# Attention with layer norm and an fp8 product on eight cores: another order of PE's work, a split front, and the last group divided by query tile

## The chip, the cores and the metric

The kernel runs on the 8 cores of one Trainium2 chip. Each core computes 256 query rows against the 1024 keys of its batch, without talking to the others. The metric is the device time of the slowest core in microseconds.

## What is computed

```python
xn = layernorm(x)                                   # x: (2, 1024, 128) f32
Q, K, V = heads(xn @ WQ), heads(xn @ WK), heads(xn @ WV)     # 16 heads of 8
score = Q @ K.T / sqrt(8) + causal mask;  score -= max(score);  p = exp(score)
attn = (p / p.sum()) @ V @ WO
ffn = dequant(fp8(bf16(xn) / s_in) @ fp8(kernel / s_k)) + bias    # bf16
out = x + attn + ffn
```

## The kernel before

**Tiling.** A core takes every fourth row of its batch: two query tiles (QT) and eight key tiles (KT) of 128 rows. Heads go in four groups (NG) of four (J). Queries are cut in eight strips of 32 rows, of which each needs only the keys up to itself.

**Two passes over scores.** The first pass finds the row maxima: ten score banks per group (`A_BANKS`, called A g.i below), each of one or two strips against up to four key tiles, written into one of three PSUM banks in a ring (`ps_a`, A_RING). VectorE (DVE) takes a bank's maximum (`take_max`, L582 and L578) and frees it; `join_max` and two more steps cut the maxima in three bf16 parts. A *turn* (T, `turn_max`) on TensorE (PE) transposes them and adds queries, into a bank of the same ring; ScalarE (ACT) writes it to `qz` for the groups 0 to 2, DVE for group 3. The second pass has five *steps* per group: *scores* (S, L792 and L798) in one of two pairs of PSUM banks, ACT's exp into `probs` (L498), *values* (V, L811), which sum into `ps_out`, one bank. After a group's last step ACT copies `ps_out` to `raw` (`take_out`, L491), PE transposes it back (*turn out*, O, L770) and DVE takes the reciprocal of the sums (L634) and multiplies (L637). D is the fp8 product.

**Front.** x is normalised in two lots: queries and the first half of the keys, then the second half (DVE, one tile on GpSimd, POOL). PE transposes (`turn_x`), ACT copies to `xnT`, PE projects (`project`, L674), ACT copies to `qk` (L450). Group 0's banks read `qk` directly, with `q_first` (L562, DVE), queries masked by head, in fp32. The other groups read `kr` and `qt`: ACT (`cut_part`, L458) and POOL (L401, L405) cut queries and keys in three bf16 parts, and DMAs from SP's and ACT's queues spread them (`spread_keys`, L317). `project_v` (L682) makes the values, ACT copies them to `vr` (L462) and then loads exp's table (L486).

**Order.** Every engine runs its instructions in the order of its program. PE's is `PLAN`, which `plan()` makes from counters: STEP_AFTER says after how many banks each step comes, TURN_AFTER the same for turns. Values follow their scores two steps behind. PE waits for a ring bank by `wait_bank` (the unit three places before must be freed). DVE goes through `UNITS` (banks, turns, turn outs and D) in PLAN's order, ACT through exps, turns and `take_out`. As letters, with x for the transposes and p for the projection of the second half of the keys, v for each half of the values, PLAN of before is

```
AAxApAAAAAvAAvAATAAAASAASAASVAAAASVAATSVAASVAAVSAASVOAASVAATSVAASVAAVSDSVOTSVSVSVVSSVOSVSVVVO
```

After the last turn out PE transposes `att` (L853) and multiplies by WO (L856); DVE adds x and the fp8 part (L649) and one DMA stores.

Of the kernel before, what the change touches and what calls it, by code (L numbers as in the profile page):

```python
# [22 lines left out]
ALU = mybir.AluOpType  # L23
# [42 lines left out]
A_BANK = 4  # L66
P_RING = 4

PV_LAG = 2

STEP_AFTER = [6, 8, 10, 14, 16, 18, 20, 22, 24, 26, 28, 30, 31, 32, 32, 34, 34, 34, 34, 34]
TURN_AFTER = [2, 16, 26, 32]
DENSE_AFTER = 30

OUT_LAG = 0

# [53 lines left out]
def plan():  # L132

    ops = [("A", 0, i) for i in range(len(A_BANKS))]
    turned, steps, total, banks = 0, 0, NG * NSTEP, (NG - 1) * len(A_BANKS)
    m = 0
    while m < banks or steps < total:

        while turned < NG and m == TURN_AFTER[turned]:
            ops.append(("turn", turned))
            turned += 1
        while steps < total and m >= STEP_AFTER[steps]:
            values = [("values", steps - PV_LAG)] if steps >= PV_LAG else []
            g, k = divmod(steps - PV_LAG, NSTEP)

            ops += values + [("scores", steps)] if k == NSTEP - 1 else [("scores", steps)] + values
            if k == OUT_LAG and g > 0:
                ops.append(("turn out", g - 1))  # L150
            steps += 1
        if m == DENSE_AFTER:
            ops.append(("dense", 0))
        if m < banks:
            ops.append(("A", m // len(A_BANKS) + 1, m % len(A_BANKS)))
        m += 1
    for n in range(total - PV_LAG, total):
        ops.append(("values", n))
    return ops + [("turn out", NG - 1)]


PLAN = plan()
UNITS = [op for op in PLAN if op[0] not in ("scores", "values")]
UNIT_AT = {unit: u for u, unit in enumerate(UNITS)}

# [3 lines left out]
def layer_kernel(nc, xk, xq, w_in, wf, s_in, s_k, bias, consts_in, bits_in, out):  # L169
    ctx = ExitStack()  # L170
    with ctx:
# [3 lines left out]
        def sem(name):  # L175
            return ctx.enter_context(nc.semaphore(name))
# [56 lines left out]
        TURN_BANKS = [0, 1, 2]  # L233
        Q_BANK, K_BANKS, V_BANKS = 3, [0, 1], [7, 3]
        ps_y, ps_attT = ps[:, 0:QT, 0:D], ps[:, QT:2 * QT, 0:128]
# [21 lines left out]
        xnT_ready = sem("xnT_ready")  # L257
        projected = sem("projected")
        qk_ready = sem("qk_ready")
        v_ready = sem("v_ready")  # L260
        v_copied = sem("v_copied")
        q_first_ready = sem("q_first_ready")
        part_ready = [sem(f"part_ready{p}") for p in range(NP)]
# [11 lines left out]
        probs_free = sem("probs_free")  # L275
        out_free = sem("out_free")
        sums_ready = sem("sums_ready")
        att_ready = sem("att_ready")
# [33 lines left out]

        def spread_keys(eng, p, n):

            eng.wait_ge(part_ready[p], n + 2)
            for i in K_TERMS[p]:
                eng.dma_start(kr[i:128:8, n, :, :].rearrange("p a t -> p (a t)"), parts[:, p, CUTS[n + 1]]  # L317
                              ).then_inc(k_loaded[n], 16)
# [11 lines left out]
        def _(sp):  # L330
# [17 lines left out]
            spread_keys(sp, 2, 0)  # L348
            spread_keys(sp, 0, 1)
            spread_keys(sp, 2, 1)  # L350
# [76 lines left out]
        def _(act):  # L427
# [20 lines left out]
            def take_qk(n):  # L448
                act.wait_ge(projected, n + 1)
                act.activation(qk[:, CUTS[n]], proj(n), ACT.Copy).then_inc(qk_ready, 1)  # L450

            def cut_part(p, n):

                if p == 0:
                    act.wait_ge(qk_ready, n + 1)
                else:
                    act.wait_ge(rest_ready, n + 1)
                act.activation(parts[:, p, CUTS[n]], (qk, rest)[p][:, CUTS[n]], ACT.Copy).then_inc(part_ready[p], 1)  # L458
# [7 lines left out]
            take_xnT(0)  # L466
            take_xnT(1)
            take_std(1)
            take_qk(0)
            cut_part(0, 0)  # L470
# [7 lines left out]
            take_qk(2)  # L478
            cut_part(0, 2)
            cut_part(1, 2)  # L480
            spread_keys(act, 1, 1)
# [6 lines left out]
            def take_out(g):  # L488

                act.wait_ge(probs_free, NSTEP * (g + 1))  # L490
                act.activation(raw[:, g, :], ps_out, ACT.Copy).then_inc(out_free, 1)  # L491

# [24 lines left out]
        def _(dve):  # L517
# [38 lines left out]

            take_rstd(1)
            normalise(1, LOTS[1][0:2])
            dve.wait_ge(consts_loaded, 16)
# [3 lines left out]
            last.then_inc(q_first_ready, 1)  # L563
            normalise(1, LOTS[1][2:])

# [39 lines left out]
            for u, unit in enumerate(UNITS):  # L605
# [6 lines left out]
                if unit[0] == "turn" and g in TURN_ON_ACT:  # L612
                    continue
                dve.wait_ge(bank_ready, u + 1)
                if unit[0] == "A":
# [15 lines left out]
                else:  # L631
# [4 lines left out]
                    for t in range(QT):  # L636
                        last = dve.tensor_tensor(att[:, t, J * g:J * (g + 1), :], heads[:, t, :, 0:DK],  # L637
                                                 sums_inverse[:, g, t, :].unsqueeze(2).broadcast_to([128, J, DK]), ALU.mult)
                        if g == NG - 1:
                            last.then_inc(att_ready, 1)  # L640
                    if g < NG - 1:
                        last.then_inc(bank_free, 1)
# [9 lines left out]
        def _(pe):  # L652
# [16 lines left out]
            def project(n):  # L669

                first, tiles = CHUNKS[n]
                pe.wait_ge(w_loaded[0], 16)
                pe.wait_ge(xnT_ready, n + 1)
                pe.matmul(proj(n), w_sb[:, min(n, 1), :],  # L674
                          xnT[:, first * 128:(first + tiles) * 128], start=True, stop=True).then_inc(projected, 1)

# [32 lines left out]
            def max_scores(g, i):  # L709
# [116 lines left out]
            for op in PLAN:  # L826
                if op[0] == "A":
                    max_scores(op[1], op[2])
                    if op == ("A", 0, 1):
                        turn_x(2)  # L830
                    if op == ("A", 0, 2):
                        project(2)
                    if op == ("A", 0, SECOND_HALF + 1):
                        project_v(0)
                    if op == ("A", 0, len(A_BANKS) - 1):
                        project_v(1)
                elif op[0] == "turn":
# [85 lines left out]
```

## Time and profile before

| | us |
|---|---|
| median of 3 runs (65.99 to 66.43) | 66.04 |
| profiled execution, device time | 66.01 |
| its span on the slowest core (core 3; the others 63.2 to 64.2) | 64.4 |
| PE busy / DVE / ACT / POOL | 52.2 / 39.0 / 32.5 / 28.9 |

The span runs from the first to the last instruction of the slowest core; the device time has 1.6 us around it. Matmuls are pipelined and their ends are modelled, so PE's busy time counts some waiting. A group's line number is that of the call in the kernel, and "idle before" is what the engine spent without work ahead of an instruction.

### The profile page before, as it was taken

Reading aid. Unit: us, or ns where it says so; the run is one execution under the profiler, and the core shown is the slowest. Engines: PE = TensorE matmul, PEld = TensorE weight load, DVE = VectorE, ACT = ScalarE, POOL = GpSimd, SP = SyncE. Lnnn points to the kernel's source line nnn. Section 1 sums busy time; section 2 is a strip of 40 time slices with the busy share of each in tenths; the row PEclk is TensorE's granted clock in tenths of the full one; section 3 lists DMA queues with packets and bytes.
Section 4 is the critical chain, followed back from the end, with each engine's and each line's share of the span. In section 5 each row is a group of like instructions: output and inputs, shape, how many; then the busy total and the mean of one; then the engine's idle time right before and its main releaser. Section 6 shows DMA issues by size and latency. Waiting matters only on the chain.

```text
span 64.4 us, 2545 instructions; the slowest of 8 cores (63.2 to 64.4 us)
## 1 busy us (share of the span) xinstructions
PE 52.2 (81%) x950; PEld 27.2 (42%) x950; DVE 39.0 (61%) x117; ACT 32.5 (50%) x49; POOL 28.9 (45%) x43
## 2 busy tenths in 40 slices
PE   0999598199969995799787999798989999994530
PEld 0333062042216882348145565335456657451310
DVE  2509695967286368999699298997467700320230
ACT  0180128826433309648623669462649689982300
POOL 4996220582764878777958798800000400000000
PEclk9999999999999999999999999999999999999955
DMA  0797510047763890000000000000000000000002
GB/s 0 120 230 179 142 30 13 16 112 186 207 164 85 228 238 3 5 10 0 0 15 0 0 10 0 0 0 10 0 0 10 5 0 10 0 0 0 10 0 82
DMA packets 4460, 3.41 MB, mean 53 GB/s; under 512 B 992, under 2 KB 4192, under 8 KB 4448
## 3 DMA queue, kind: packets, MB, share of 16 engines
q1 hardware_dynamic: 3296, 2.23, 14.3%
q10 hardware_dynamic: 1152, 1.02, 5.9%
q8 instruction: 8, 0.13, 0.9%
q14 instruction: 4, 0.03, 0.2%
HBM read 1.15 MB, written 0.13 MB: 20 GB/s over the span
## 4 chain that ended last, share of the span: by engine, by line
PE 53%; DVE 22%; issue 11%; DMA 6%; ACT 2%; DVEq 1%; ACTq 0%
PE ps L735 16%; PE ps L811 14%; PE ps L792 8%; DVE half_max L582 6%; DMA xs<-xq 6%; DVE stats L529 3%; PE ps L741 2%; DVE xn L302 2%; PE ps L770 2%; PE ps L752 2%; PE ps L682 2%; PE ps L674 2%; DVE q_first L562 2%; DVE moments L535 1%; PE ps L856 1%
## 5 line engine op out<-in xcount | busy, mean ns | idle before, releaser
L582 DVE TENSOR_REDUCE half_max<-ps 128x1 f32<-128x512 f32 (+1 forms) x32 | 19.4, 648 | 5.6 <-PE ps L741 4.3
L498 ACT ACTIVATE probs<-ps 128x1024 f32<-128x1024 f32 (+1 forms) x20 | 18.2, 937 | 6.6 <-PE ps L798 6.5
L811 PE MATMUL ps<-probs,vr 128*32 128x256 f32 (+7 forms) x256 | 11.6, 293 | 0.0
L735 PE MATMUL ps<-kr,qt 64*32 64x512 bf16 (+3 forms) x144 | 8.8, 330 | 1.6 <-DVE half_max L582 1.3
L735 PE MATMUL ps<-qk,q_first 64*32 64x512 f32 (+3 forms) x96 | 7.0, 490 | 1.8 <-DVE q_first L562 1.3
L792 PE MATMUL ps<-qz,kr 64*128 64x256 bf16 (+7 forms) x128 | 7.6, 225 | 0.1
L656 PE MATMUL ps<-idle 128*128 128x512 bf16 x14 | 5.7, 591 | 1.6 <-DVE idle L518 1.6
L741 PE MATMUL ps<-bits 64*32 64x128 bf16 x128 | 5.9, 216 | 0.2 <-issue 0.2
L735 PEld LDWEIGHTS ps<-kr,qt 64*32 64x32 bf16 x144 | 3.0, 89 | 6.6 <-issue 6.3
L578 DVE TENSOR_REDUCE half_max<-ps 128x2 f32<-128x256 f32 (+1 forms) x8 | 4.2, 558 | 2.0 <-PE ps L741 1.9
L811 PEld LDWEIGHTS ps<-probs,vr 128*32 128x32 f32 x256 | 4.7, 109 | 1.7 <-issue 0.3
L401 POOL TENSOR_TENSOR rest<-qk,parts 128x512 f32<-128x512 f32 (+1 forms) x3 | 3.2, 1058 | 4.8 <-ACT parts L458 4.8
L634 DVE RECIPROCAL sums_inverse<-ps 128x8 f32<-128x8 f32 x4 | 0.8, 204 | 6.9 <-PE ps L770 6.8
L792 PEld LDWEIGHTS ps<-qz,kr 64*128 64x128 bf16 x128 | 3.2, 94 | 4.0 <-issue 3.6
L423 POOL TENSOR_TENSOR dense_bias<-dense,bias_sb 128x256 bf16<-128x256 bf16 x1 | 0.7, 671 | 8.4 <-DVE dense L629 8.4
L798 PE MATMUL ps<-bits 64*128 64x64 bf16 x64 | 4.2, 189 | 0.0
L735 PEld LDWEIGHTS ps<-qk,q_first 64*32 64x32 f32 x96 | 2.2, 105 | 4.8 <-issue 4.5
L656 PEld LDWEIGHTS ps<-idle 128*128 128x128 bf16 x14 | 1.9, 141 | 4.9 <-issue 4.9
L405 POOL TENSOR_TENSOR parts<-rest,parts 128x512 bf16<-128x512 f32 (+1 forms) x3 | 3.0, 997 | 2.1 <-ACT parts L458 2.1
L741 PEld LDWEIGHTS ps<-bits 64*32 64x32 bf16 x128 | 3.3, 92 | 1.2 <-issue 1.0
L360 POOL MEMSET kr<- 128x4096 f32 x1 | 3.5, 3511 | 0.4 <-POOLq L860 0.4
L529 DVE BATCH_NORM_STATS2 stats<-xs 128x6 f32<-128x128 f32 x10 | 2.1, 276 | 2.3 <-DMA xs<-xq 2.3
(78 smaller groups left out, 74.2 us busy)
## 6 DMA issues: line engine op xcount, KB each, us to landing
kr<-parts SPq DMA_DIRECT2D x10, 128.0 KB, 3.1
xs<-xk ACTq DMA_DIRECT2D x1, 256.0 KB, 3.9
w_sb<-w_in ACTq DMA_DIRECT2D x2, 128.0 KB, 4.9
xs<-xk SPq DMA_DIRECT2D x1, 256.0 KB, 5.7
qt<-parts SPq DMA_DIRECT2D x4, 64.0 KB, 2.0
kr<-parts ACTq DMA_DIRECT2D x2, 128.0 KB, 3.4
xs<-xq SPq DMA_DIRECT2D x1, 128.0 KB, 3.7
qt<-parts ACTq DMA_DIRECT2D x2, 64.0 KB, 2.7
```

The lines of the kernel that those rows point to most:

```text
L360: pool.memset(kr[:].rearrange("p n a t -> p (n a t)").bitcast(fp32), BF16_ONES).then_inc(rows_set, 1)
L401: pool.tensor_tensor(rest[:, CUTS[n]], qk[:, CUTS[n]], parts[:, 0, CUTS[n]], ALU.subtract).then_inc(rest_ready, 1)
L498: act.activation(probs[:, n % P_RING, :].rearrange("p (b c) -> p b c", b=2)[:, :, 0:used], ps_scores[:, n % S_RING, :, 0:used], ACT.Exp, s ...
L529: last = dve.bn_stats(stats[:, t, :], xs[:, t, :])
L578: return dve.tensor_reduce(flat[:, ends[0]:ends[1] + 1:ends[1] - ends[0]], bank[:, 0:2 * 128 * pieces[0][3]].rearrange("p (u k) -> p u k", ...
L582: last = dve.tensor_reduce(flat[:, at:at + 1], bank[:, col:col + 128 * tiles], AX.X, ALU.max, negate=True)
L656: pe.matmul(ps[:, 7, :], idle[:, 0:128], idle[:], start=True, stop=True)
L735: last = pe.matmul(bank[STRIP * n:STRIP * (n + 1), col:col + tiles * 128], queries, keys, start=(m == 0), stop=not masked and m == len(pie ...
L741: last = pe.matmul(bank[STRIP * n:STRIP * (n + 1), col:col + 128], strip_eye[rows, 0:STRIP], mask[rows, :], start=False, stop=col == maske ...
L792: pe.matmul(banks[:, h, at:at + width(t)], tile_keys(2 * g + a, t)[rows], qz[rows, 2 * g + a, STRIP * t:SQ], start=(at == 0), stop=False, ...
L798: last = pe.matmul(banks[:, h, col:col + 2 * width(t)].rearrange("p (a q) -> p a q", a=2)[:, :, 0:STRIP], mask[rows, :], strip_eye[rows, 0 ...
L811: last = pe.matmul(ps_out[32 * j:32 * j + 32, STRIP * t:SQ], vr[:, t, VC * (J * g + j):VC * (J * g + j) + VW], probs[:, n % P_RING, at:at ...
```

## The change

**Order.** `plan()` now reads PLAN from a string of letters. x, p and the two v are in it, p behind the fourth bank of group 0 instead of the third, the v behind A0.9 and A1.1. From group 1 on, one or two banks stand between steps, never four. `probs` has six buffers instead of four (P_RING).

**Front.** The projection of the first half of the keys is made as two halves of 256 columns, the second into bank 6, from where DVE copies it to `qk`; ACT copies the first. Group 0's banks and ACT's `cut_part(0, 1)` wait for both. DVE makes `q_first` before the second lot's reciprocal and tiles, all four of which now stand behind the copy. ACT's `take_qk(0)` goes before `take_std(1)`. Of the three DMAs that spread part 0 of the second half of the keys, two move from SP's queue to ACT's, behind `cut_part(0, 2)`.

**Last group.** ACT's copy to `raw`, PE's transposes, DVE's reciprocal and its product are done for each of the two query tiles alone, each transpose in a ring bank of its own.

```diff
-P_RING = 4
+P_RING = 6
+ORDER = (
+    "AAxAApAAAAAAvAAvATAAASAASASAAVSAVSAVAAVTAVAASASAAVSASAVAVATS"
+    "AVSAASVAASSVVTOSOSVSDVVSSVVSVOVVO"
+)
@@ plan
+    names = {"T": "turn", "S": "scores", "V": "values", "O": "turn out", "D": "dense", "x": "turn x", "p": "project", "v": "project v"}
+    count, ops = {}, []
+    for c in ORDER:
+        n = count.get(c, 0)
+        count[c] = n + 1
+        ops.append(("A", *divmod(n, len(A_BANKS))) if c == "A" else (names[c], n))
+    return ops
@@ sync
-            spread_keys(sp, 0, 1)
+            spread_keys(sp, 0, 1, [2])
@@ scalar
             def take_qk(n):
                 act.wait_ge(projected, n + 1)
-                act.activation(qk[:, CUTS[n]], proj(n), ACT.Copy).then_inc(qk_ready, 1)
+                if n == 1:
+                    act.activation(qk[:, CUTS[1]][:, 0:C // 2], proj(1)[:, 0:C // 2], ACT.Copy).then_inc(qk_ready, 1)
+                else:
+                    act.activation(qk[:, CUTS[n]], proj(n), ACT.Copy).then_inc(qk_ready, 1)
@@ cut_part
+                    if n == 1:
+                        act.wait_ge(qk_half_ready, 1)
...
+            take_qk(0)
             take_std(1)
-            take_qk(0)
...
             cut_part(0, 2)
+            spread_keys(act, 0, 1, [0, 1])
             cut_part(1, 2)
@@ take_out
+                if g < NG - 1:
+                    act.activation(raw[:, g, :], ps_out, ACT.Copy).then_inc(out_free, 1)
+                else:
+                    for t in range(QT):
+                        act.activation(raw[:, g, t * 128:(t + 1) * 128], ps_out[:, t * 128:(t + 1) * 128], ACT.Copy).then_inc(out_free, 1)
@@ vector
-            take_rstd(1)
-            normalise(1, LOTS[1][0:2])
             dve.wait_ge(consts_loaded, 16)
             dve.wait_ge(qk_ready, 1)
             for a in range(J // 2):
                 last = dve.tensor_scalar(q_first[:, a, :], qk[:, 0:SQ], const("heads")[:, a:a + 1], None, ALU.mult)
             last.then_inc(q_first_ready, 1)
-            normalise(1, LOTS[1][2:])
+            take_rstd(1)
+            dve.wait_ge(half_projected, 1)
+            dve.tensor_copy(qk[:, CUTS[1]][:, C // 2:], ps[:, K_HALF_BANK, 0:C // 2]).then_inc(qk_half_ready, 1)
+            normalise(1, LOTS[1])
...
+            for t in range(QT):
+                dve.wait_ge(out_turned, t + 1)
+                heads = ps_a[:, (len(UNITS) - 1 + t) % A_RING, 0:128].rearrange("p (j e) -> p j e", j=J)
+                dve.reciprocal(sums_inverse[:, NG - 1, t, :], heads[:, :, DK]).then_inc(sums_ready, 1)
+                dve.wait_ge(sums_ready, NG + t)
+                dve.tensor_tensor(att[:, t, J * (NG - 1):, :], heads[:, :, 0:DK],
+                                  sums_inverse[:, NG - 1, t, :].unsqueeze(2).broadcast_to([128, J, DK]), ALU.mult).then_inc(att_ready, 1)
@@ project
+                if n == 1:
+                    pe.matmul(proj(n)[:, 0:C // 2], w_sb[:, 1, :], turned_x[:, 0:C // 2], start=True, stop=True).then_inc(projected, 1)
+                    pe.matmul(ps[:, K_HALF_BANK, 0:C // 2], w_sb[:, 1, :], turned_x[:, C // 2:], start=True, stop=True
+                              ).then_inc(half_projected, 1)
@@ max_scores, group 0
+                    pe.wait_ge(qk_half_ready, 1)
@@ turn_out
+                if g == NG - 1:
+                    wait_used(u + 1 - A_RING)
+                    for t in range(QT):
+                        pe.wait_ge(out_free, g + 1 + t)
+                        pe.transpose(ps_a[:, (u + t) % A_RING, 0:128], raw[:, g, t * 128:(t + 1) * 128], const("eye")).then_inc(out_turned, 1)
+                    return
```

## Rows read from the trace of the kernel before

**Rows 1.** Page of the slowest core: busy time by engine, and the chain by engine.

```profile
PE 52.2 (81%) x950; PEld 27.2 (42%) x950; DVE 39.0 (61%) x117; ACT 32.5 (50%) x49; POOL 28.9 (45%) x43
...
PE 53%; DVE 22%; issue 11%; DMA 6%; ACT 2%; DVEq 1%; ACTq 0%
```

**Rows 2.** Windows by stage: stretch, its length, busy time and count of each engine.

```profile
core 3: us, PE busy (x) PEld busy (x) DVE busy (x) ACT busy (x) POOL busy (x), PEclk, DMA share, GB/s
...
27.80:46.70 18.90, 16.89 (x444) 9.29 (x444) 15.29 (x38) 11.03 (x14) 11.35 (x18) 1.00 0.01 3
46.70:58.30 11.60, 11.20 (x286) 6.76 (x282) 4.49 (x17) 9.09 (x12) 0.67 (x1) 1.00 0.01 4
```

**Rows 3.** Waits of PE over the whole span: total us, times, longest us.

```profile
PE ps L735 <- DVE half_max L582: 1.8, 4, 0.7
```

**Rows 4.** Timeline, 10.5 to 14.3 us: start, length, engine, line, operation [idle before].

```profile
10.54 0.36 ACT L450 ACTIVATE qk<-ps 128x256 f32<-128x256 f32 x1
...
11.56 0.85 POOL L401 TENSOR_TENSOR rest<-qk,parts 128x256 f32<-128x256 f32 x1 [3.06 <-ACT parts L458]
11.58 0.60 ACT L450 ACTIVATE qk<-ps 128x512 f32<-128x512 f32 x1 [0.17 <-PE ps L674]
11.80 0.76 DVE L562 TENSOR_SCALAR q_first<-qk,consts 128x256 f32<-128x256 f32 x1
...
12.48 0.59 DVE L302 TENSOR_SCALAR xn<-xs,moments,rstd 128x128 f32<-128x128 f32 x2
...
12.81 1.32 PE L735 MATMUL ps<-qk,q_first 64*32 64x512 f32 x16 [1.33 <-DVE q_first L562]
...
13.04 1.17 POOL L401 TENSOR_TENSOR rest<-qk,parts 128x512 f32<-128x512 f32 x1 [0.63 <-ACT parts L458]
...
13.66 0.57 DVE L570 TENSOR_SCALAR half_inverse<-inverse 128x2 f32<-128x2 f32 x1 [0.51 <-DVE inverse L568]
```

**Rows 5.** Timeline, 14.6 to 28 us: group 0 and what follows it.

```profile
14.66 1.06 PE L735 MATMUL ps<-qk,q_first 64*32 64x512 f32 x8
...
15.65 1.12 PE L674 MATMUL ps<-xnT,w_sb 128*128 128x512 f32 x2
...
18.96 1.12 PE L735 MATMUL ps<-qk,q_first 64*32 64x512 f32 x12 [0.49 <-DVE half_max L582]
...
22.99 1.16 PE L682 MATMUL ps<-w_sb,xnT 128*128 128x128 f32 x8
...
24.86 1.28 ACT L486 ACT_TABLE_LOAD   x1
...
26.27 0.58 ACT L508 ACTIVATE qz<-ps 128x512 bf16<-128x512 f32 x1
...
27.79 0.39 PE L792 MATMUL ps<-qz,kr 64*128 64x256 bf16 x4
```

**Rows 6.** Timeline, 31 to 35 us: one bunch of banks and its surroundings.

```profile
31.08 0.61 PE L735 MATMUL ps<-kr,qt 64*32 64x512 bf16 x12
...
31.60 0.69 DVE L582 TENSOR_REDUCE half_max<-ps 128x1 f32<-128x512 f32 x1 [0.59 <-PE ps L735]
...
32.44 0.40 PE L735 MATMUL ps<-kr,qt 64*32 64x512 bf16 x4 [0.74 <-DVE half_max L582]
...
32.77 0.40 PE L792 MATMUL ps<-qz,kr 64*128 64x96 bf16 x8
...
34.79 0.41 PE L752 MATMUL ps<-qt,bits 128*64 128x512 bf16 x2 [0.39 <-DVE half_max L582]
```

**Rows 7.** Timeline, 58 to 60 us: the last group's copy and reciprocal.

```profile
58.34 0.38 ACT L491 ACTIVATE raw<-ps 128x256 f32<-128x256 f32 x1 [0.69 <-PE ps L811]
...
59.38 0.21 DVE L634 RECIPROCAL sums_inverse<-ps 128x8 f32<-128x8 f32 x1 [2.75 <-PE ps L770]
```

**Rows 8.** Groups by line and shape, DVE and ACT: busy us, mean ns | idle before.

```profile
L629 DVE TENSOR_SCALAR dense<-ps,scale_both 128x256 bf16<-128x256 f32 x1 | 0.5, 483 | 0.0
...
L514 ACT ACTIVATE attT<-ps 128x128 f32<-128x128 f32 x2 | 0.5, 278 | 1.7 <-PE ps L853 1.7
```

More of the change, by code:

```diff
@@ L66 @@
 A_BANK = 4
-P_RING = 4
[L69 to L77, printed above, removed]
+P_RING = 6
[3 more added lines that the diff above has]
+)
 TURN_ON_ACT = (0, 1, 2)
@@ L132, in plan @@
 def plan():
[L136 to L159, printed above, removed]
+    names = {"T": "turn", "S": "scores", "V": "values", "O": "turn out", "D": "dense", "x": "turn x", "p": "project", "v": "project v"}
[5 more added lines that the diff above has]
+    return ops
 PLAN = plan()
-UNITS = [op for op in PLAN if op[0] not in ("scores", "values")]
+UNITS = [op for op in PLAN if op[0] in ("A", "turn", "turn out", "dense")]
 UNIT_AT = {unit: u for u, unit in enumerate(UNITS)}
@@ L233, in layer_kernel @@
         TURN_BANKS = [0, 1, 2]
-        Q_BANK, K_BANKS, V_BANKS = 3, [0, 1], [7, 3]
+        Q_BANK, K_BANKS, K_HALF_BANK, V_BANKS = 3, [0, 1], 6, [7, 3]
         ps_y, ps_attT = ps[:, 0:QT, 0:D], ps[:, QT:2 * QT, 0:128]
@@ L258, in layer_kernel @@
         projected = sem("projected")
+        half_projected = sem("half_projected")
         qk_ready = sem("qk_ready")
@@ L261, in layer_kernel @@
         v_copied = sem("v_copied")
+        qk_half_ready = sem("qk_half_ready")
         q_first_ready = sem("q_first_ready")
@@ L276, in layer_kernel @@
         out_free = sem("out_free")
+        out_turned = sem("out_turned")
         sums_ready = sem("sums_ready")
@@ L311, in spread_queries, with spread_keys @@
                 eng.dma_start(qt[i:128:8, :, :].rearrange("p a t -> p (a t)"), parts[:, p, 0:SQ]).then_inc(q_loaded, 16)
-        def spread_keys(eng, p, n):
+        def spread_keys(eng, p, n, terms=None):
             eng.wait_ge(part_ready[p], n + 2)
-            for i in K_TERMS[p]:
+            for i in terms or K_TERMS[p]:
                 eng.dma_start(kr[i:128:8, n, :, :].rearrange("p a t -> p (a t)"), parts[:, p, CUTS[n + 1]]
@@ L490, in take_out @@
                 act.wait_ge(probs_free, NSTEP * (g + 1))
-                act.activation(raw[:, g, :], ps_out, ACT.Copy).then_inc(out_free, 1)
+                if g < NG - 1:
[3 more added lines that the diff above has]
+                        act.activation(raw[:, g, t * 128:(t + 1) * 128], ps_out[:, t * 128:(t + 1) * 128], ACT.Copy).then_inc(out_free, 1)
             def exponentiate(n):
@@ L613, in _ @@
                     continue
+                if unit == ("turn out", NG - 1):
+                    continue
                 dve.wait_ge(bank_ready, u + 1)
@@ L638, in _ @@
                                                  sums_inverse[:, g, t, :].unsqueeze(2).broadcast_to([128, J, DK]), ALU.mult)
[L639 to L642, printed above, removed]
+                    last.then_inc(bank_free, 1)
                     if g == NG - 2:
@@ L673, in project @@
                 pe.wait_ge(xnT_ready, n + 1)
-                pe.matmul(proj(n), w_sb[:, min(n, 1), :],
-                          xnT[:, first * 128:(first + tiles) * 128], start=True, stop=True).then_inc(projected, 1)
+                turned_x = xnT[:, first * 128:(first + tiles) * 128]
+                if n == 1:
+                    pe.matmul(proj(n)[:, 0:C // 2], w_sb[:, 1, :], turned_x[:, 0:C // 2], start=True, stop=True).then_inc(projected, 1)
+                    pe.matmul(ps[:, K_HALF_BANK, 0:C // 2], w_sb[:, 1, :], turned_x[:, C // 2:], start=True, stop=True
+                              ).then_inc(half_projected, 1)
+                else:
+                    pe.matmul(proj(n), w_sb[:, min(n, 1), :], turned_x, start=True, stop=True).then_inc(projected, 1)
             def project_v(n):
@@ L828, in _ @@
                     max_scores(op[1], op[2])
[L829 to L836, printed above, removed]
+                elif op[0] == "turn x":
+                    turn_x(2)
+                elif op[0] == "project":
+                    project(2)
+                elif op[0] == "project v":
+                    project_v(op[1])
                 elif op[0] == "turn":
```

## The prediction

> **What bounds the kernel now.** I read the head of the page first: TensorE (PE) has by far the most work, and 53% of the chain that ended last is its instructions [rows 1]. VectorE (DVE) holds 22% of that chain though it is busy for 39.0 of 64.4 us only, so the two hand work to each other somewhere. Where, the windows by stage tell [rows 2]: from 27.80 to 46.70, where score banks, scores and values alternate, PE is without work for 18.90 - 16.89 = 2.01 us and DVE is busy for 15.29 us, neither full; from 46.70 to 58.30 PE lacks 0.40 us. The list of waits names the cause: PE's score matmuls (L735) waited 1.8 us for DVE's reductions (L582) [rows 3]. A score bank is one of three in a ring, so each bank waits for the reduction of the bank three places before. In the plan of before, banks stand in bunches of two to four with a stretch of scores and values behind; in a bunch PE runs into the ring, and in the stretch behind it DVE starves.
>
> One such place is at 31 us [rows 6]: three banks in 0.61 us, then PE stops at the fourth for 0.74 us until the first of the three is reduced (31.60 + 0.69, and 0.15 us until PE goes), and for 0.39 us at 34.79. A second such place begins at 40.51.
>
> Busy time hides part of this. A matmul's row goes on while its pipeline empties, so short stops inside a bunch aren't idle in the windows. Counted from start to start, PE has from 31.08 to 34.79 three banks (0.61), one (0.33), a score step, a value step and two banks more, 2.3 us in 3.71 us: 1.4 us of stalls where the rows show 0.74 + 0.39. The place at 40.51 gives 1.4 in the same way, and three pairs of banks that took longer than their like give 0.4, 0.5 and 0.1 us: 3.8 us in all. So the stalls from the first scores (27.79) to the last values (58.3) are between 2.4 us (windows) and 3.8 us (starts).
>
> **The change, part by part.** The sum has four terms.
>
> 1. *Front, to the first score bank.* Before, it starts at 12.81: the two q_first end at 11.80 + 0.76 = 12.56, and 0.25 us later PE goes [rows 4]. Ahead of them on DVE stood the reciprocal and two xn tiles of lot 1; these move behind. ScalarE's (ACT's) qk(0) goes ahead of std(1), but it ended at 10.90 even behind it. Without the two tiles (0.59 us) both q_first are over by 11.97 at the latest, and by 11.9 if each takes what DVE's instruction of the same shape takes (L629, 0.48 us [rows 8]). They no longer decide. What does is the new copy: the second half of the keys' projection, out at about 11.55 (ACT took the whole at 11.58), goes through DVE. The trace has no such copy. Bounds: 0.36 us, ACT's copy of as many elements (10.54), and 0.76 us, the q_first that ran beside GpSimd (POOL). I take L629's 0.48, also from PSUM and of the same size: 11.60 + 0.48 = 12.08, plus 0.25 as before, gives 12.33. Gain 0.48 us (0.2 to 0.6). ACT's half is done by about 11.5, hidden. cut_part(0, 1) waits for the copy and starts at 12.17 instead of 12.27, so the keys' spreading DMAs, which hang on it, don't become late.
>
> DVE now has all four xn tiles behind the copy: 2 x 0.59 = 1.18 us, 12.08 to 13.26, where x (the transposes of the second half) comes up at 12.33 + 1.26 = 13.59. Here is a risk. The second q_first took 0.76 us and ended 0.15 us after POOL's 11.56 + 0.85; L570 lasted until 14.23, with POOL's next two-input instruction over at 14.21 [rows 4]. DVE was held while POOL worked. In the new order POOL's take_rest(1) begins at 12.17 + 0.63 + 0.14 = 12.94, and the fourth tile at 12.08 + 0.88 = 12.96: a toss-up. The Trainium skill, SBUF — State Buffer, in its section on the two sides of SBUF, states that DVE and GpSimd share one port pair as an exclusive lock, held for a whole instruction. By that rule the fourth tile waits whenever POOL is first; the trace agrees (0.76 us).
>
> If it is held, it ends at about 14.26 rather than 13.26; the first reduction then starts near 14.8 instead of 14.2, and A0.3's wait for it (below) grows by 0.6 us. I take it as not held, and keep 0.6 us for the range.
>
> 2. *Group 0 up to the first scores.* Before, A0.2 alone stood between x and p and took 15.65 - 14.66 = 0.99 us, and the banks after p stopped at 18.96 for 0.49 us, since the reduction of A0.3 could only start behind p [rows 5]. Now p stands behind A0.3, so that reduction runs under p, and the 0.49 us go. In exchange A0.3 waits for A0.0's reduction, which can't start before 14.23 (DVE is held by L570 as before): 14.23 + 0.69 + 0.15 = 15.07, where PE comes at 12.33 + 1.26 + 0.59 + 0.6 = 14.78. So -0.29. With A0.3 the last before p it takes about 0.99 us itself, not 0.6; but A0.2 takes 0.6. Net gain of this part: 0.2 us, 0.7 us with the front. v0, v1 only change places with banks; v1 stands behind A1.1, so ACT's take_v(1), its table load and then T0's copy, which are in this order on ACT, follow v1's end: before 22.99 + 1.09 = 24.08, now 24.42 - 0.7 = 23.7. The table load (1.28 us) thus moves from 24.86 to about 24.5 and the qz copy ends at about 26.45 instead of 26.85 [rows 5]. PE waits there: A1.5 needs T0's bank. Behind it come A1.5 (0.35 us) and the first scores, at about 26.97 instead of 27.79. Before, qz was not what held the scores; the ring was (A1.2 to A1.5 one by one behind DVE). T0's own wait of 0.68 us for max_parts goes, as the reductions of group 0 now end before v1.
>
> First two terms: 27.79 - 26.97 = 0.8 us (0.2 with the tile held and a slow copy, 1.3 if the banks pack better).
>
> 3. *From the first scores to the last values*, 30.5 us before. The same instructions are left in both orders: 24 banks, 20 scores, 20 values, three turns, O0 to O2 and the dense product. The new order sets one or two banks between each two steps. A bank's reduction takes DVE at most 0.69 us, and PE now comes with a bank about every 0.8 us, so the ring is free when PE comes: I followed it place by place with these durations and find no stop over 0.3 us. Steps run up to five ahead of their values where P_RING is 6, exps on ACT (1.02 us each, 17.6 us in all in 30 us) stay behind S_RING's two as before. So 2.4 to 3.8 us of stalls go but for about 0.5 us. The price: a lone bank costs PE 32.77 - 32.44 = 0.33 us, banks in a row 0.61 / 3 = 0.20 us [rows 6]. Ten banks become single (A1.8, A2.1, A2.2, A2.5, A2.8, A3.1 to A3.5): 10 x 0.13 = 1.3 us. Lower end 2.4 - 0.5 - 1.3 = 0.6 us, upper end 3.8 - 0.5 - 0.7 = 2.6 us (if half of the singles overlap what is beside them). I take 1.2 us, nearer to the lower end, as DVE is busy for four fifths of the stretch and some stops will stay. T3, O0, O1 and the dense product come close together near the end, each with more than 0.8 us to its user: nothing.
>
> 4. *Last group.* Before: one copy of 256 columns (0.38 us), both transposes, one reciprocal, two products. Now by query tile: ACT's copy of 128 columns takes 0.28 us [rows 8] and the second starts 0.25 us after the first; the first transpose goes 0.1 us earlier, and the first reciprocal, at 58.34 + 0.28 + 0.14 + 0.30 + 0.09 = 59.15 instead of 59.38 [rows 7]. But DVE now has two reciprocals and two waits in a row, so the second product ends at about 60.06, 0.07 us later than before, while PE takes the first tile 0.25 us earlier and the second follows singly instead of behind the first. Gain 0.1 us (-0.2 to +0.3).
>
> Sum: 0.8 + 1.2 + 0.1 = 2.1 us. The profiled execution took 66.01 us (span 64.4), the median of the runs is 66.04: 66.0 - 2.1 = 63.9 us.
>
> **Rivals.** *Forecast*, 63.9 us (63.2 to 64.7): 0.50.
>
> *DVE paces the banks anyway*: the stops only move, because the reductions with the joins need 15.3 us of these 18.9 us and lone banks leave nothing over. Then only the terms of front and end are left: 66.0 - 0.8 - 0.1 = 65.1 us. For it: DVE's share in the chain. Against: DVE was idle too, waiting for PE (0.59 us at 31.60, and three times more). 0.20.
>
> *All stalls go and lone banks cost nothing*: 66.0 - 1.0 - 2.6 - 0.1 = 62.3 us. Against it, 0.33 us at 32.44. 0.11.
>
> *No change that can be measured*: the tile held by POOL (0.6 us gone) and term 3 at nothing: 66.0 - 0.2 - 0.1 = 65.7 us. 0.12.
>
> *Slower*: PE pays for every change between banks, scores and values, as each works with another piece of the array (64 x 32, 64 x 128, 128 x 32 in the rows). Runs of banks behind the first scores go from 11 to 17. To end over 66.7 us these 6 extra runs must eat 2.1 + 0.66 us, on top of the 1.3 us already paid: from 0.46 us more for each on. The rows show 0.13 us for a bank set apart. The Trainium skill, TensorEngine Tiling (Array Packing), Tiling Modes, speaks against this change: a change of tiling mode drains the engine. By that rule the new order has 69 such changes where there were 65, and four more at 0.13 us would take 0.5 us from the gain. 0.07.
>
> **How the numbers follow.** About 1% (0.66 us) is what a measurement can tell from no change. Forecast, no stalls left, and most of the paced case (65.1 is under 65.38) are faster: 0.50 + 0.11 + 0.16 = 0.77. Same: 0.12 + 0.04 = 0.16. Slower: 0.07. The range takes the ends of the terms, from 62.4 to 65.4, and leaves out the last two cases.
>
> **What would show it.** Right: first score bank at about 12.3 us; no stop of PE at 18.96; first scores near 27.0; PE's waits for L582 from 27 us on below 0.8 us instead of 1.8; PE idle in that stretch under 1 us; last values near 56.3 on the old clock. Wrong: the fourth xn tile lasting until 14.2 us; the table load still ahead of T0 with PE idle for over 1 us; lone banks at 0.4 us or more; kr's second half landing later than A1.6.

## The result, and the profile after

The changed kernel took 63.09 us (median; 62.89 to 63.35), the kernel before, beside it, 66.02 us: a ratio of 0.955 (0.949 to 0.961). The forecast was 63.9 us, its range 62.4 to 65.4. The profiled execution took 62.89 us; its slowest core, core 1, has a span of 61.4 us where before it was 64.4. (In some executions of every kernel one or more cores show a lower granted clock and the time is longer; the medians and ratios below leave these out.) In the new numbering the score matmuls are L742 (they were L735), the reductions L577, scores L805, values L824.

Page of the changed kernel, busy time by engine and the chain that ended last, against [rows 1]:

```profile
PE 52.5 (86%) x952; PEld 28.0 (46%) x952; DVE 39.2 (64%) x119; ACT 32.1 (52%) x50; POOL 28.6 (47%) x43
...
PE 70%; DVE 8%; issue 6%; DMA 6%; ACT 5%; DVEq 0%; ACTq 0%
```

The work is the same; VectorE's share of the chain fell from 22% to 8%. The windows from the first scores to the last copy of values, against both stretches of [rows 2] together:

```profile
core 1: us, PE busy (x) PEld busy (x) DVE busy (x) ACT busy (x) POOL busy (x), PEclk, DMA share, GB/s
27.70:55.60 27.90, 27.68 (x723) 16.25 (x718) 19.10 (x52) 19.96 (x25) 12.43 (x20) 1.00 0.01 4
```

Before, PE was busy for 16.89 + 11.20 = 28.09 of 30.50 us, now for 27.68 of 27.90: 2.41 us without work have become 0.22. PE's waits over the span, against [rows 3]:

```profile
PE ps L742 <- ACT qz L502: 0.9, 1, 0.9
...
PE ps L742 <- DVE qk L558: 0.7, 1, 0.7
...
PE ps L742 <- DVE half_max L577: 0.3, 1, 0.3
```

The 1.8 us for VectorE's reductions are 0.3 now, and a wait for ScalarE's `qz` of 0.9 us is there instead. The timeline of the front, against [rows 4]:

```profile
9.57 0.60 ACT L429 ACTIVATE xnT<-ps 128x512 f32<-128x512 f32 x1 [0.51 <-PE ps L667]
...
10.66 0.62 DVE L554 TENSOR_SCALAR q_first<-qk,consts 128x256 f32<-128x256 f32 x2 [0.49 <-ACT qk L437]
...
11.52 0.42 DVE L558 COPY qk<-ps 128x256 f32<-128x256 f32 x1 [0.15 <-PE ps L678]
11.86 1.11 DVE L286 TENSOR_SCALAR xn<-xs,moments,rstd 128x128 f32<-128x128 f32 x4
...
12.09 1.41 PE L742 MATMUL ps<-qk,q_first 64*32 64x512 f32 x16 [0.68 <-DVE qk L558]
...
12.81 1.17 POOL L385 TENSOR_TENSOR rest<-qk,parts 128x512 f32<-128x512 f32 x1 [0.93 <-ACT parts L447]
12.89 0.15 DVE L563 RECIPROCAL inverse<-scales 128x2 f32<-128x2 f32 x1
...
13.16 0.85 DVE L565 TENSOR_SCALAR half_inverse<-inverse 128x2 f32<-128x2 f32 x1
...
13.99 1.92 DVE L577 TENSOR_REDUCE half_max<-ps 128x1 f32<-128x512 f32 x3
```

The copy in the first line has its like in the kernel before:

```profile
9.65 0.60 ACT L445 ACTIVATE xnT<-ps 128x512 f32<-128x512 f32 x1 [0.51 <-PE ps L666]
```

The first bank starts at 12.09 instead of 12.81; counted from this copy, ACT's of the transposed first half of the keys (xnT), that is 2.52 us instead of 3.16, a lead of 0.64 us. The four tiles of xn get through in 1.11 us; it is `half_inverse` that VectorE spends 0.85 us on, on two elements per row, while GpSimd works, and the first reduction comes behind it at 13.99. Group 0 and what follows, against [rows 5]:

```profile
16.13 1.12 PE L681 MATMUL ps<-xnT,w_sb 128*128 128x512 f32 x2
...
19.57 0.91 PE L742 MATMUL ps<-qk,q_first 64*32 64x384 f32 x16 [0.25 <-DVE half_max L577]
...
23.36 1.16 PE L688 MATMUL ps<-w_sb,xnT 128*128 128x128 f32 x8
...
27.36 0.34 PE L742 MATMUL ps<-kr,qt 64*32 64x384 bf16 x4 [0.94 <-ACT qz L502]
...
27.71 0.39 PE L805 MATMUL ps<-qz,kr 64*128 64x256 bf16 x4
```

```profile
23.19 0.60 ACT L451 ACTIVATE vr<-ps 128x512 f32<-128x512 f32 x1 [2.48 <-PE ps L688]
24.61 0.60 ACT L451 ACTIVATE vr<-ps 128x512 f32<-128x512 f32 x1 [0.83 <-PE ps L688]
25.23 1.28 ACT L476 ACT_TABLE_LOAD   x1
...
26.64 0.58 ACT L502 ACTIVATE qz<-ps 128x512 bf16<-128x512 f32 x1
```

The first scores come at 27.71, where they were at 27.79. Counted from the same copy it is 18.14 us in both: all of the lead is gone by then. ScalarE's rows say what stands in front of them: value copy, table load, `qz`. The tail, against [rows 7]:

```profile
55.60 0.45 ACT L485 ACTIVATE raw<-ps 128x128 f32<-128x128 f32 x2 [0.98 <-PE ps L824]
...
56.43 0.18 DVE L643 RECIPROCAL sums_inverse<-ps 128x4 f32<-128x4 f32 x1 [0.71 <-PE ps L779]
```

So the span's 3.0 us split into 27.79 - 27.71 = 0.08 up to the first scores, (58.34 - 27.79) - (55.60 - 27.71) = 2.66 from there to the last copy, and the rest, about 0.25, behind it.

### The profile page after: what moved, and what is told of

The parts are those of the page before. It is cut to its first block, busy times and chain, and to the rows that moved or that the text cites. A ratio compares the mean times of both kernels' runs of the same rounds, so it can differ in the third digit from the quotient of the medians.

```text
span 61.4 us, 2566 instructions; the slowest of 8 cores (60.5 to 61.4 us)
## 1 busy us (share of the span) xinstructions
PE 52.5 (86%) x952; PEld 28.0 (46%) x952; DVE 39.2 (64%) x119; ACT 32.1 (52%) x50; POOL 28.6 (47%) x43
## 4 chain that ended last, share of the span: by engine, by line
PE 70%; DVE 8%; issue 6%; DMA 6%; ACT 5%; DVEq 0%; ACTq 0%
PE ps L742 21%; PE ps L824 17%; PE ps L805 11%; DMA xs<-xq 6%; PE ps L688 4%; PE ps L748 3%; PE ps L667 2%; DVE stats L523 2%; PE ps L783 2%; PE ps L681 2%; PE ps L759 2%; DVE xn L286 2%; PE ps L811 2%; PE ps L867 1%; PE ps L767 1%
## 5 line engine op out<-in xcount | busy, mean ns | idle before, releaser
L577 DVE TENSOR_REDUCE half_max<-ps 128x1 f32<-128x512 f32 (+1 forms) x32 | 20.0, 652 | 5.5 <-PE ps L748 4.6
L824 PE MATMUL ps<-probs,vr 128*32 128x224 f32 (+7 forms) x256 | 11.2, 292 | 0.0
L742 PE MATMUL ps<-kr,qt 64*32 64x512 bf16 (+3 forms) x144 | 9.2, 331 | 1.0 <-ACT qz L502 0.9
L742 PE MATMUL ps<-qk,q_first 64*32 64x512 f32 (+3 forms) x96 | 7.8, 490 | 1.0 <-DVE qk L558 0.7
L805 PE MATMUL ps<-qz,kr 64*128 64x256 bf16 (+7 forms) x128 | 7.5, 225 | 0.1
L824 PEld LDWEIGHTS ps<-probs,vr 128*32 128x32 f32 x256 | 5.0, 109 | 3.0 <-issue 2.0
L805 PEld LDWEIGHTS ps<-qz,kr 64*128 64x128 bf16 x128 | 3.2, 94 | 4.4 <-issue 4.0
L742 PEld LDWEIGHTS ps<-kr,qt 64*32 64x32 bf16 x144 | 3.0, 89 | 4.3 <-issue 3.0
L742 PEld LDWEIGHTS ps<-qk,q_first 64*32 64x32 f32 x96 | 2.2, 105 | 4.5 <-issue 4.4
L429 ACT ACTIVATE xnT<-ps 128x512 f32<-128x512 f32 (+1 forms) x3 | 1.6, 526 | 3.8 <-PE ps L667 3.8
L502 ACT ACTIVATE qz<-ps 128x512 bf16<-128x512 f32 x3 | 1.8, 591 | 3.4 <-PE ps L767 3.4
```

What stands on the lines that cost most here:

```text
L577: last = dve.tensor_reduce(flat[:, at:at + 1], bank[:, col:col + 128 * tiles], AX.X, ALU.max, negate=True)
L742: last = pe.matmul(bank[STRIP * n:STRIP * (n + 1), col:col + tiles * 128], queries, keys, start=(m == 0), stop=not masked and m == len(pie ...
L805: pe.matmul(banks[:, h, at:at + width(t)], tile_keys(2 * g + a, t)[rows], qz[rows, 2 * g + a, STRIP * t:SQ], start=(at == 0), stop=False, ...
L824: last = pe.matmul(ps_out[32 * j:32 * j + 32, STRIP * t:SQ], vr[:, t, VC * (J * g + j):VC * (J * g + j) + VW], probs[:, n % P_RING, at:at ...
```

## Experiments

### Which part brings it: each undone or done alone

**Old order in the changed kernel.**

```diff
-    "AAxAApAAAAAAvAAvATAAASAASASAAVSAVSAVAAVTAVAASASAAVSASAVAVATS"
-    "AVSAASVAASSVVTOSOSVSDVVSSVVSVOVVO"
+    "AAxApAAAAAvAAvAATAAAASAASAASVAAAASVAATSVAASVAAVSAASVOAASVAATSVA"
+    "ASVAAVSDSVOTSVSVSVVSSVOSVSVVVO"
```

> The changed kernel with the order of before (the string of letters of before; front, six probs buffers and last group stay as changed). Theory: the even order from the first scores on is what brought the gain (2.7 of 3.0 us of span by the two traces), so this goes back to 65.2 to 65.8 us, with PE idle of about 2 us between first scores and last values. Rival, the forecast's own split (front and group 0 0.8 us, order 1.2 us): 64.2 to 64.5 us.

Measured: 65.42 us, ratio 0.985 (0.977 to 0.993), the theory's number. The window from the first scores (28.08) to the last copy of values (58.02):

```profile
28.08:58.02 29.94, 27.65 (x722) 15.95 (x718) 19.73 (x54) 20.13 (x26) 12.01 (x19) 1.00 0.01 3
```

PE lacks 2.29 us in 29.94 again. The old order alone makes the stretch 29.94 - 27.89 = 2.05 us longer; the 0.6 us up to the 30.55 of the kernel before are not the order's in this run, and which of the other edits holds them isn't shown.

**New order in the kernel before.** Only the string, `plan()` and six buffers are taken over.

```diff
-P_RING = 4
+P_RING = 6
+ORDER = (...)
```

> The kernel before with only the new order of the plan and six probs buffers; front and last group as before. Theory: nearly the whole gain, 63.2 to 63.7 us, first scores at about 27.8 us as in both traces although the first bank starts at 12.8. Rival, the forecast's split: 64.6 to 65.0 us.

Measured: 64.52 us, ratio 0.974 (0.964 to 0.983), between the theory's 63.7 and the rival's 64.6. Its core 1:

```profile
12.65 2.19 PE L719 MATMUL ps<-qk,q_first 64*32 64x512 f32 x16 [2.13 <-DVE q_first L546]
```

```profile
12.00:14.00 2.00, 1.35 (x16) 0.45 (x16) 1.91 (x4) 0.76 (x2) 1.65 (x3) 0.55 0.33 82
...
29.04:56.91 27.87, 27.66 (x722) 16.25 (x718) 19.03 (x52) 19.96 (x25) 11.87 (x19) 1.00 0.01 4
```

From 29.04, its first scores, to the last copy of values (56.91) it takes 27.87 us, of which PE lacks 0.21: the whole gain of that stretch is there without any other edit. What it loses lies ahead. PE waited 2.13 us for the first bank, and then the granted clock (column PEclk) is 0.55 on average, so for most of that window at the lower of its two levels, 1.2 GHz; two banks took 2.19 us instead of the 1.32 of [rows 4]. Core 0 of the same execution, whose granted clock is 1.00 from 12 to 16 us:

```profile
12.75 1.32 PE L719 MATMUL ps<-qk,q_first 64*32 64x512 f32 x16 [1.33 <-DVE q_first L546]
...
16.21 1.13 PE L658 MATMUL ps<-xnT,w_sb 128*128 128x512 f32 x2
...
19.55 0.89 PE L719 MATMUL ps<-qk,q_first 64*32 64x384 f32 x16 [0.25 <-issue]
...
27.59 0.40 PE L776 MATMUL ps<-qz,kr 64*128 64x256 bf16 x4
```

There the first scores come 27.59 - 12.75 = 14.84 us behind the first bank and 18.00 us behind ACT's copy of xnT (at 9.59 on this core), against 18.14 us in both the kernel before and the changed kernel. Where the clock stays up, the old front costs nothing up to the first scores.

**Old front in the changed kernel.** PE projects the first half of the keys in one piece again and ScalarE copies the whole of it; the reciprocal and two tiles of xn stand ahead of `q_first`.

```diff
-            take_qk(0)
             take_std(1)
+            take_qk(0)
...
+            take_rstd(1)
+            normalise(1, LOTS[1][0:2])
...
-            dve.tensor_copy(qk[:, CUTS[1]][:, C // 2:], ps[:, K_HALF_BANK, 0:C // 2]).then_inc(qk_half_ready, 1)
```

> The changed kernel with the front of before (one projection of 512 columns copied by ACT, reciprocal and two tiles ahead of q_first). Theory: the 0.64 us by which the first bank starts earlier are lost again before the first scores, because DVE's first reduction starts at 14.0 to 14.2 in both (half_inverse held by POOL) and the qz copy stands behind the table load; 63.1 to 63.4 us. Rival: the front is worth its 0.5 to 0.7 us, 63.6 to 63.8 us.

Measured: 63.95 us, ratio 0.962 (0.951 to 0.973), some 0.6 us over the changed kernel (63.34 us in a later comparison on this chip), an interval that doesn't exclude a difference of nothing. In its profile too the clock fell at the front, on cores 0, 3 and 7 (on core 3 ahead of the wait for the first bank). Core 7 and, for comparison, core 6, where it stayed at 1.00:

```profile
12.63 2.19 PE L730 MATMUL ps<-qk,q_first 64*32 64x512 f32 x16 [2.15 <-DVE q_first L551]
```

```profile
12.49 1.32 PE L730 MATMUL ps<-qk,q_first 64*32 64x512 f32 x16 [1.35 <-DVE q_first L551]
```

On core 6 the first scores come at 27.30, 14.81 us behind the first bank and again 18.00 us behind ACT's copy of xnT (at 9.30). So on such a core the lead of the new front is lost as the theory had it. That the time is nearer to the rival's has to come from elsewhere; the cores with the lower clock are the likely place, which no run here isolates.

**Old last group in the changed kernel.**

```diff
-                    for t in range(QT):
-                        act.activation(raw[:, g, t * 128:(t + 1) * 128], ps_out[:, t * 128:(t + 1) * 128], ACT.Copy).then_inc(out_free, 1)
+                act.activation(raw[:, g, :], ps_out, ACT.Copy).then_inc(out_free, 1)
```

> The changed kernel with the last group's copy, transposes and division in one piece again. Theory from the traces (last values to end 6.10 us before, 5.84 after): 0.2 to 0.3 us slower than the changed kernel, 63.3 to 63.4 us. Forecast's term: 0.1 us, 63.2 us. Rival: the difference in the traces is the clock of the last stage, and the split is worth nothing, 63.1 us.

Measured: 63.62 us, ratio 0.957 (0.948 to 0.965). On its core 1 the copy starts at 55.29 and the store ends at 58.96 + 0.41 = 59.37, 4.08 us; in the changed kernel it is 55.60 to 59.20 + 0.41, 4.01 us. Worth 0.07 us by the trace, less than the times can tell, and near the forecast's 0.1. In the kernel before, core 3 took 58.34 to 62.19 + 0.40 = 62.59, 4.25 us; its granted clock from 61.00 to 62.60 is 0.59 on average, where both other traces have 1.00 to the end, and from the copy to the start of the store it took 3.85 us where the other seven cores took 3.69 to 3.71. So most of the theory's 0.2 to 0.3 us was the clock of the last stage, as the rival said, but not all.

### What holds the first scores

**The changed kernel itself**, beside the next three on one chip.

> The changed kernel itself, with nothing edited, on the same chip as the three edits that follow, so that they can be set against its times there. Both theories: a ratio to the kernel before near 0.955, as in the first comparison (0.949 to 0.961).

Measured: 63.34 us, ratio 0.957 (0.949 to 0.966).

**Table load moved.** The warm exponential, and with it the load, goes from behind the two value copies to ahead of them.

```diff
+            act.activation(warm[:], eps[:], ACT.Exp).then_inc(table_loaded, 1)
...
-            act.activation(warm[:], eps[:], ACT.Exp).then_inc(table_loaded, 1)
```

> Edit: the small exponential that brings in ScalarE's table moves from behind the copies of the two value banks to ahead of them, where ScalarE idles 2.48 us in front of the first copy. Theory: in the changed kernel the first scores (27.71 us) are set by the chain second value copy (24.61), table load (1.28), warm exponential, copy of qz (26.64 to 27.22); TensorE idles 0.94 us behind it. With the load out of that chain the qz copy can follow the turn of maxima (about 25.2 us) and the first scores come 0.7 to 1.0 us earlier: 62.1 to 62.5 us by the changed kernel's 63.1. Rival: the first scores then wait for something else that is ready at the same time (the maxima of VectorE, or the DMA of the spread keys), or the time is lost again behind the scores where VectorE and ScalarE pace: 62.9 to 63.2.

Measured: 62.73 us, ratio 0.948 (0.941 to 0.956), 0.6 us under the changed kernel, between the theory's 62.5 and the rival's 62.9; the two intervals overlap, so the trace has to decide. ScalarE and PE on core 1 (granted clock 0.999):

```profile
21.68 1.28 ACT L472 ACT_TABLE_LOAD   x1 [1.28 <-issue]
...
25.12 0.60 ACT L502 ACTIVATE qz<-ps 128x512 bf16<-128x512 f32 x1 [0.33 <-PE ps L767]
```

```profile
11.68 1.41 PE L742 MATMUL ps<-qk,q_first 64*32 64x512 f32 x16 [0.68 <-DVE qk L558]
...
26.22 0.39 PE L805 MATMUL ps<-qz,kr 64*128 64x256 bf16 x4
```

The load lies in time that ScalarE spent waiting, and `qz` now waits for PE, not for the load. From the first bank to the first scores it takes 26.22 - 11.68 = 14.54 us, against 27.71 - 12.09 = 15.62 in the changed kernel: 1.08 us. From there to the last copy it takes 54.44 - 26.22 = 28.22 us instead of 27.89, so 0.3 us of the gain are lost again; PE has no listed wait there, and the banks took 7.41 us from start to start instead of 7.03.

**Scale factors moved.** VectorE's three small instructions go behind the reduction of A0.3.

```diff
+                    if (g, unit[2]) == (0, 3):
+                        take_factors()
```

> Edit: VectorE's three small instructions on the scale factors (reciprocal, half_inverse, scale_both) move from ahead of the first reduction of maxima to behind the reduction of bank 3 of the first group. Theory: half_inverse took 0.85 us beside a two-input instruction of GpSimd and held back the first reduction until 13.99 us, though its bank was ready near 13.2; taken away, the reductions of group 0 and the bank A0.3 start up to 0.7 us earlier, and the time falls by 0.2 to 0.5 us, to 62.6 to 62.9, as far as the later wait for the table load lets it through. Rival: all of it goes into the idle TensorE ahead of the first scores (0.94 us there grows by what is gained): 63.0 to 63.2.

Measured: 62.89 us, ratio 0.950 (0.942 to 0.958). VectorE on core 1:

```profile
13.37 1.29 DVE L579 TENSOR_REDUCE half_max<-ps 128x1 f32<-128x512 f32 x2 [0.73 <-PE ps L746]
...
16.58 0.17 DVE L566 TENSOR_SCALAR half_inverse<-inverse 128x2 f32<-128x2 f32 x1
```

The reduction now waits for PE, as it should, 1.60 us behind the first bank's start (11.77) instead of 1.90, and `half_inverse`, once GpSimd rests, takes 0.17 us instead of 0.85. The first scores come 27.11 - 11.77 = 15.34 us behind the first bank, 0.28 earlier. The times don't settle whether 0.2 or 0.5 us come of it: 0.45 us by the medians, in intervals that overlap.

**Both.**

> Both edits at once: the table load ahead of the value copies, and the three small instructions on the scale factors behind the reduction of bank 3. Theory (two waits one behind the other hide each other's gain): 61.7 to 62.2 us, more than the sum of what the two edits bring alone. Rival: the front is set by VectorE's reductions of group 0 whatever stands ahead of them, and neither edit moves the first scores by more than 0.2 us: 62.8 to 63.1.

Measured: 62.26 us, ratio 0.939 (0.932 to 0.946): 1.1 us or 1.7% under the changed kernel, faster than both kernels. First bank to first scores: 25.80 - 11.42 = 14.38 us on core 1. The two gains add up (0.6 and 0.45); the theory, that each hides the other's gain, falls, and the time lies just outside its range. By the trace they add up to slightly less: 15.62 - 14.38 = 1.24 us, against 1.08 + 0.28.

### What in the order counts

**Four buffers of probabilities.**

```diff
-P_RING = 6
+P_RING = 4
```

> Edit: the changed kernel with 4 buffers of probabilities, as before the change, in place of 6. Theory: the even order itself took the stalls away; the values follow their scores within 4 steps, so with 4 buffers the exponentials wait only for values that stand next in the order: 63.0 to 63.4 us, no difference that counts beside the changed kernel's 63.1 to 63.4. Rival: the fifth and sixth buffers are what lets ScalarE run ahead; with 4 it waits for TensorE's values at the places where four scores are open, the ring of scores fills, and TensorE stalls again: 63.8 to 65.0.

Measured: 63.39 us, ratio 0.959 (0.955 to 0.962), like the changed kernel's 0.957. The two more buffers do nothing that can be measured; the order does it.

**All banks behind the first turn in pairs.** The ten lone banks (each `A` alone) are joined.

```diff
-...ATAAASAASASAAVSAVSAVAAVTAVAASASAAVSASAVAVATSAVSAASVAASSVVT...
+...ATAAASAASSAAVSAAVSVAAVTAAVAASSAAVSAASVAAVTSAAVSAASVAASSVVT...
```

> Edit: the order string alone. The ten banks of maxima that stand alone between steps (of 40 in the order string) are joined with a neighbour, so that the later groups come in pairs throughout; scores, values and turns keep their sequence. 23 runs of banks become 18. The forecast priced a lone bank 0.13 us above half a pair (0.33 against 0.20), so pairs would save 1.3 us for ten: 61.8 to 62.3 us if no stall comes back. Theory now: the spacing is what removed the stalls of VectorE's ring of three banks, and part comes back: 62.6 to 63.6. Rival: the lone banks are free (TensorE loads weights or waits there anyway) and stalls come back in full: 64 or more.

Measured: 64.02 us, ratio 0.967 (0.963 to 0.971), slower than the changed kernel by 0.7 us or so. The rival named this time, but for a reason that falls. One lone bank in the changed kernel and the step behind it:

```profile
32.38 0.40 PE L742 MATMUL ps<-kr,qt 64*32 64x512 bf16 x4
...
32.70 0.65 PE L824 MATMUL ps<-probs,vr 128*32 128x64 f32 x16
```

A pair in the order of pairs, and the places where PE stopped:

```profile
33.08 0.41 PE L742 MATMUL ps<-kr,qt 64*32 64x512 bf16 x8
...
33.42 0.64 PE L824 MATMUL ps<-probs,vr 128*32 128x96 f32 x16
```

```profile
29.43 0.40 PE L805 MATMUL ps<-qz,kr 64*128 64x64 bf16 x8 [0.35 <-ACT probs L492]
...
38.35 0.64 PE L824 MATMUL ps<-probs,vr 128*32 128x256 f32 x8 [0.40 <-ACT probs L492]
...
42.05 0.41 PE L759 MATMUL ps<-qt,bits 128*64 128x512 bf16 x2 [0.30 <-issue]
...
42.64 0.44 PE L767 MATMUL ps<-bits,max_parts 128*64 128x64 bf16 x16 [0.19 <-DVE max_parts L596]
```

From start to start a lone bank holds PE for 0.32 us and a pair for 0.34. Summed so from the first scores to the end of the last values (each row's time up to the next row's start, less the idle time listed), banks took 5.86 us in pairs and 7.03 us before the joining: 1.17 us saved. But 1.24 us of listed stops came in, turns took 0.6 us more and values 0.2 us more, so the stretch is 1.0 us longer. The stops at 29.43 and 38.35 are waits for exponentials, both close behind two scores that stand side by side; that at 42.64 is a turn's wait for the maxima, and for the 0.30 us at 42.05 the trace names no releaser.

**Pairs and both front edits.**

> Three edits of the changed kernel at once: the order in pairs, the table load ahead of the value copies, and the small instructions on the scale factors behind the reduction of bank 3. Theory: the gains at the front (1.0 us, measured with both at once) and of the order add up, since they lie in different stretches: what pairs alone bring, less 1.0 to 1.1 us (61.5 to 62.5 if pairs alone give 62.6 to 63.6). Rival: with the earlier first scores TensorE comes to wait for VectorE's reductions in pairs: no faster than 62.3 us, the time with the two front edits alone.

Measured: 63.03 us, ratio 0.952 (0.949 to 0.956), 1.0 us under the pairs alone: front and order add up.

**Two joins only**, in the kernel with both front edits.

```diff
-...SAASASAAVSAVSAVAAVTAVAASASAAVSASAVAVATS...
+...SAASASAAVSAAVSVAAVTAVAASASAAVSASAAVAVTS...
```

> Edit: the kernel with both front edits (62.3 us), and in its order string two joins only: two banks of group 2 and two of group 3 that stand alone beside a step of values become pairs; no two scores come to stand side by side through it, and no turn of maxima moves next to a pair. Theory: the all-pairs order lost its gain where scores stood side by side (TensorE waited 0.35 and 0.40 us for the exponentials) and where a turn followed a pair at once (0.30 and 0.19 us); the pairs as such saved 1.3 us for five joins, so two joins in harmless places save about 0.5 us: 61.6 to 62.0 us, a ratio of 0.929 to 0.936 to the kernel before. Rival: any bunching of maxima brings VectorE's or ScalarE's lateness back, and two joins bring nothing or cost: 62.2 to 62.8 us.

Measured: 61.86 us on another chip, ratio 0.940 (0.934 to 0.947), not to be told from the 0.939 without the joins. The time lies in the theory's range, the ratio, which takes out the chip, above it. On core 1 one joined pair took from 30.32 to 30.66, 0.34 us, the other from 38.23 to 38.88, 0.65 us, as long as two lone banks. So a join saved 0.3 us in one place and nothing in the other. Why the second pair is that long isn't settled; no wait is listed there.

## Why the forecast came out so

*Term 1, front to the first bank:* 0.48 us forecast, 0.72 measured between the two slowest cores, 0.64 counted from ACT's copy of xnT. The copy on VectorE took 0.42 us, inside the bounds and under the 0.48 taken. The toss-up went as taken: the tiles of xn were over at 12.97 and not held by GpSimd.

*Term 2, group 0 to the first scores, is the step that failed.* 0.2 us of gain were forecast; from the first bank to the first scores it became 15.62 us where it had been 27.79 - 12.81 = 14.98, a loss of 0.64 us, the whole lead of the new front. Up to p the forecast was right: it has A0.3 wait for the late reduction of A0.0 and p start at 15.07 + 0.99 = 16.06, and p started at 16.13. With the old front p starts at 16.21 (core 0 of the new order alone), so the lead is already lost there: A0.2 and A0.3 hold PE for 2.11 us (14.02 to 16.13) instead of 1.62 (14.59 to 16.21). The claim that failed is that the reduction of A0.3 runs under p "and the 0.49 us go". The stop moved one bank on instead of going: it stands at 19.57, 0.25 us listed (with the old front at 19.55), and p and the three banks up to it take 3.44 us where it was 3.31 with 0.49 listed [rows 5]. So v1 ended at 24.45 instead of 23.7, and the chain named in the forecast (value copy, table load, `qz`, A1.5) handed these 0.75 us on to the first scores: 27.71 for 26.97. That this chain holds them is shown by moving the load: 1.08 us. VectorE's late start behind `half_inverse` is worth 0.28 us of it. The forecast had that start in its sum ("held by L570 as before") and didn't ask what it costs the banks behind p.

*Term 3 had the right mechanism and too small a size:* 1.2 us forecast, 2.66 measured, just over its upper end of 2.6. The new order alone takes the stretch to 27.87 us, all of it; the old order in the changed kernel gives 2.05 us back. The price of a lone bank was right (0.13 forecast; joining ten of them saved 1.17 us, 0.12 each). What was mis-sized are the stops. Listed idle time fell by 2.41 - 0.22 = 2.19 us, and busy time fell by 28.09 - 27.68 = 0.41 though lone banks add 1.2: so 2.19 + 0.41 + 1.2 = 3.8 us of stops went between the two kernels, by this reckoning (about 3.2 against the old order in the changed kernel), where the forecast let 2.5 go of 2.4 to 3.8. It counted the hidden stops from start to start, found 3.8, and then took a value near the lower end because VectorE is busy for four fifths of the stretch. That was the wrong sign to go by: VectorE is busy for 19.10 us of 27.90 now, a larger share than its 15.29 + 4.49 of 30.50 [rows 2], and PE has no listed wait for it there.

*Term 4:* 0.1 us forecast, 0.07 by the experiment; the 0.25 us between the two profiles also hold the lower clock of the kernel before in its last stage.

*The rivals.* "DVE paces the banks" falls: PE's waits for its reductions are 0.3 us in all, none of them behind the first scores. "All stalls go and lone banks cost nothing" had the stops right and the banks wrong. "Slower" by changes of the array's form is not borne out: with 17 runs of banks in the stretch the scores took 7.26 us of PE, with the 12 runs of the order in pairs 7.32 us. The Trainium skill, TensorEngine Tiling (Array Packing), Tiling Modes, says that a change of mode drains the engine; if so, its price here is inside the 0.12 us of a lone bank. The same section of the Trainium skill says that different tiles can work in parallel, and that agrees with a pair in 0.34 us where one bank takes 0.32: a bank's matmuls lie on four of the eight 64 x 32 tiles, the next bank's on the other four (`half_of` in the kernel).

That the sum came out 0.8 us off (63.9 for 63.09) is two errors against each other: 0.7 us too much up to the first scores, 1.5 us too little behind them. That they pull opposite ways is luck. The range is said to take the ends of the terms, but their upper ends, 1.3 + 2.6 + 0.3 = 4.2 us, give 61.8 and not 62.4.

## What to carry to other kernels

Size stops from start to start, not from the idle column alone; here the larger figure, 3.8 us, was the better one. After an edit at the front follow its gain to the next wait that ends last; here a late first reduction swallowed it, and then a table load stood in front of the first scores, and ScalarE had 2.48 us of idle time ahead into which it could be put. Spacing work evenly for a ring costs something at each change (0.12 us for a lone bank here), and joining it again can cost more: here 1.24 us of stops came back for 1.17 us saved.

## What the runs showed of the hardware

With the new order and the old front PE's wait for the first bank differs from core to core, and on some cores the granted clock was at the lower level right behind it: core 7 of the old front in the changed kernel waited 2.15 us and then took 2.19 us for two banks, core 6 waited 1.35 us and took 1.32. The length of the wait alone doesn't tell: in the new order alone core 3 waited 1.54 us and got 0.57 from 12 to 16 us, core 5 waited 2.06 us and kept 1.00. Nor does the old front alone: in the profile of the kernel before all eight cores waited 1.32 to 1.34 us and kept 1.00. With the new front (0.68 us) the clock was 1.00 on all eight cores of the changed kernel from 12 to 16 us, but core 3 of the kernel with the table load moved was at 0.50 there; on it the clock had fallen before 12 us. The forecast had not counted this. How much of the front's worth it is hasn't been measured by itself.

VectorE's `half_inverse` (SBUF to SBUF, 128x2) took 0.85 us beside GpSimd's two-input instruction and 0.17 us without; it ended at 14.01, right behind GpSimd's 12.81 + 1.17 = 13.98, and before the change at 14.23 behind 14.21 [rows 4]. The reciprocal just before, beside the same instruction, took 0.15 us. The Trainium skill, SBUF — State Buffer, on SBUF's two sides, says that GpSimd and some forms of VectorE's instructions take a shared port pair as an exclusive lock; these numbers agree, for an instruction with two elements to a row.
